# A new order of weights, tiles and projection units in the lead of an attention and feed-forward kernel

### What is the reference?

```python
def attn(x, Wq, bq, Wk, bk, Wv, bv, Wp, bp):      # x: (4, 4096, 1024) f32, 16 heads of 64
    q, k, v = heads(x @ Wq + bq), heads(x @ Wk + bk), heads(x @ Wv + bv)
    att = q @ k.T / sqrt(64)                        # causal, and every 4th key is masked out
    att = softmax(where(mask, att, -inf))
    return merge(att @ v) @ Wp + bp
def ffn(x, W, b, logits, u):                        # one of 8 matrices is chosen
    idx = argmax(log_softmax(logits) - log(-log(u)))
    return x @ W[idx] + b[idx]
x = x + layernorm(attn(layernorm(x)))
x = x + layernorm(ffn(layernorm(x)))
```

### Which lines change?

The order of the lead's units changes: all of group 0's keys but two stand ahead of the fourth tile, group 0's values stand ahead of the queries, and tiles 6 to 9 come behind the keys of group 1. The key weights are loaded in halves of 512 whole rows (`load_rows`) instead of halves of 512 columns, so the first key unit waits for each half on the way through its eight matmuls. The value weights are loaded second and the query weights third. Tiles 3 to 5 wait for the first half of the key weights, 6 to 9 for the first half of the value weights, and 10 on for the first half of the query weights. The small constants are issued ahead of tile 3, and the model of time in `make_order` gets other arrival times.

```diff
 def lead_units():
-    v = [("V", g, sc, eh) for g in (0, 1) for sc in range(3) for eh in range(2)]
-    out = t[:3] + k0[:2] + t[3:4] + k0[2:4] + t[4:5] + k0[4:6] + t[5:6] + k0[6:]
-    out += k1[:1] + t[6:7] + k1[1:3] + t[7:8] + k1[3:4] + [("N", "K", 0, 0)] + k1[4:5] + t[8:9] + k1[5:7] + t[9:]
-    out += k1[7:] + [("N", "K", 0, 1)] + q[:4] + [("N", "K", 1, 0)] + q[4:] + [("N", "K", 1, 1)]
-    out += v[:2] + [("N", "Q", 0, 0)] + v[2:5] + [("N", "Q", 0, 1)] + v[5:8] + [("C", 0)] + v[8:]
+    v0, v1 = [[("V", g, sc, eh) for sc in range(3) for eh in range(2)] for g in (0, 1)]
+    nk, nq = [("N", "K", g, h) for g in range(2) for h in range(2)], [("N", "Q", 0, h) for h in range(2)]
+    out = t[:3] + k0[:6] + t[3:4] + k0[6:] + t[4:6] + k1[:5] + nk[:1] + k1[5:] + nk[1:2]
+    out += t[6:7] + v0[:2] + t[7:8] + nk[2:3] + v0[2:4] + t[8:9] + nk[3:] + v0[4:5] + t[9:] + v0[5:]
+    out += q + v1[:1] + nq[:1] + v1[1:3] + nq[1:] + v1[3:5] + [("C", 0)] + v1[5:]
     return out
...
 def make_order():
-    ln = {i: 5.0 + 2.7 * i for i in range(10)}
+    ln = {i: [6.0, 8.7, 11.4, 18.5, 21.2, 23.9, 35.0, 37.7, 42.0, 45.0][i] for i in range(10)}
+    come = {("K", 0, 0): 18.0, ("V", 0, 0, 0): 36.0, ("Q", 0, 0): 53.0}
...
         if u[0] == "T":
             now = max(now, ln[u[1]] + 4.3)
+        now = max(now, come.get(u, 0.0))
...
-    ln.update({14 + i: end["V", 1, 1, 1] + 4.0 * i for i in range(6)})
+    ln.update({14 + i: end["V", 1, 1, 1] + 5.0 + 4.0 * i for i in range(6)})
...
-    sp.append((-393.5, "consts", 1))
+    sp.append((-396.5, "consts", 1))
...
-                if g == 0 and e % 4 == 0:
-                    PE.wait_ge(s_w["wk", e // 4], 16)
                 for c in range(c0, c1):
+                    if (g, e) == (0, 0) and c % 4 == 0:
+                        PE.wait_ge(s_w["wk", c // 4], 16)
                     mm = PE.matmul(ps[:, 0:384], wkb[:, c, 128 * e:128 * e + 128], fm[g % 2][:, c, :],
...
-        def load(name, dst, src, h):
-            G.dma_start(out=dst[:, :, 512 * h:512 * h + 512],
-                        in_=src[:, 512 * h:512 * h + 512].rearrange("(c p) f -> p c f", p=128)
-                        ).then_inc(s_w[name, h], 16)
...
             if kind == "weights":
-                load("wk", wkb, wk_d, 0)
-                load("wk", wkb, wk_d, 1)
+                load_rows("wk", wkb, wk_d, 0)
+                load_rows("wk", wkb, wk_d, 1)
                 G.wait_ge(s_w["wk", 1], 16)
+                load_rows("wv", wvb, wv_d, 0)
+                load_rows("wv", wvb, wv_d, 1)
+                G.wait_ge(s_w["wv", 1], 16)
                 load_rows("wq", wqb, wq_d, 0)
                 load_rows("wq", wqb, wq_d, 1)
-                G.wait_ge(s_w["wq", 0], 16)
-                load_rows("wv", wvb, wv_d, 0)
-                load_rows("wv", wvb, wv_d, 1)
...
                 if i == 3:
-                    S.wait_ge(s_lead[0], 16)
+                    S.wait_ge(s_w["wk", 0], 16)
                 if i == 6:
-                    S.wait_ge(s_w["wk", 1], 16)
+                    S.wait_ge(s_w["wv", 0], 16)
...
                 if i == 10:
-                    S.wait_ge(s_w["wq", 1], 16)
+                    S.wait_ge(s_w["wq", 0], 16)
```

### Where does the old version spend its time?

One profiled execution on the slowest core, in us unless ns is written; L12 is line 12 of the kernel. 1 busy time (PEld: TensorE's weight loads), 2 busy tenths in 40 slices (PEclk: granted clock), 3 DMA queues, 4 the chain that ended last, 5 costly groups with the idle time before them and its releaser, 6 DMA issues.

```text
span 794.6 us, 13005 instructions; the slowest of 8 cores (786.7 to 794.6 us)
## 1 busy us (share of the span) xinstructions
PE 688.0 (87%) x3764; PEld 296.2 (37%) x3764; DVE 447.4 (56%) x748; ACT 516.3 (65%) x686; POOL 115.9 (15%) x214
## 2 busy tenths in 40 slices
PE   1599897798999999999999988999999999994773
PEld 1353343343444443344434333333334333341221
DVE  5253767567662735633333232576667677674697
ACT  3353166254887787887778678887878888883011
POOL 0110022123112211111211512011011011001000
PEclk9989999899999999999999989999999999998697
DMA  9895668551643250206000446012322322323122
GB/s 209 202 175 114 160 139 168 134 116 47 146 114 87 24 125 28 55 15 119 17 14 15 63 57 174 14 41 68 88 73 74 87 81 81 92 83 114 40 58 92
DMA packets 78483, 71.60 MB, mean 90 GB/s; under 512 B 60368, under 2 KB 62672, under 8 KB 78416
## 3 DMA queue, kind: packets, MB, share of 16 engines
q1 hardware_dynamic: 71728, 59.63, 29.7%
q0 software_dynamic: 6688, 11.14, 9.0%
HBM read 60.66 MB, written 8.52 MB: 87 GB/s over the span
## 4 chain that ended last, share of the span: by engine, by line
PE 62%; issue 11%; DVE 9%; DMA 8%; ACT 6%; SPq 1%; POOL 1%; another core or an unknown queue 1%; DVEq 0%; ACTq 0%; POOLq 0%
PE yab L658 17%; PE sps L626 11%; PE pj L583 9%; PE pj L567 8%; PE pj L611 5%; PE pj L602 5%; ACT Pr L989 5%; PE pj L576 5%; DMA zb<-zscr 2%; DMA zr<-yev 2%; DMA wkb<-wk 1%; DMA xin<-xkv 1%; DVE lnst L684 1%; DVE lnst L685 1%; DVE Vsb L707 1%
## 5 line engine op out<-in xcount | busy, mean ns | idle before, releaser
L989 ACT ACTIVATE Pr<-sps,negc 128x1024 bf16<-128x1024 f32 (+1 forms) x416 | 430.0, 1079 | 123.8 <-PE sps L628 116.3
L658 PE MATMUL yab<-Pr,Vsb 128*65 128x512 bf16 (+2 forms) x960 | 209.5, 346 | 6.6 <-DVE yev L786 3.9
L1034 POOL TENSOR_TENSOR Pr<-Pr,mk_sb 128x172 bf16<-128x172 bf16 x192 | 100.0, 540 | 537.5 <-ACT Pr L989 537.4
L626 PE MATMUL sps<-QY,Ksb 64*128 64x512 bf16 (+2 forms) x480 | 135.2, 347 | 16.9 <-ACT Pr L989 11.2
L628 PE MATMUL sps<-QY,Ksb 64*128 64x512 bf16 (+2 forms) x480 | 136.5, 350 | 0.0
L658 PEld LDWEIGHTS yab<-Pr,Vsb 128*65 128x65 bf16 x960 | 100.6, 112 | 89.3 <-issue 15.5
L602 PE MATMUL pj<-wpb,QY 128*128 128x512 bf16 x256 | 69.4, 403 | 16.2 <-DVE QY L797 10.9
L626 PEld LDWEIGHTS sps<-QY,Ksb 64*128 64x128 bf16 x480 | 35.2, 93 | 116.0 <-issue 108.3
L707 DVE TENSOR_TENSOR Vsb<-pj,bvb 128x512 bf16<-128x512 f32 x48 | 33.1, 691 | 65.6 <-PE pj L583 54.0
L576 PE MATMUL pj<-fmQ,wqb 128*128 128x512 bf16 x256 | 60.6, 380 | 2.0 <-ACT QY L972 1.2
L567 PE MATMUL pj<-fmA,wkb 128*128 128x384 bf16 x256 | 51.5, 345 | 11.5 <-DMA wkb<-wk 4.8
(11 more groups left out here) (90 smaller groups left out, 626.6 us busy)
## 6 DMA issues: line engine op xcount, KB each, us to landing
xin<-xkv SPq DMA_DIRECT2D x21, 512.0 KB, 4.9
zb<-zscr SPq DMA_DIRECT2D x32, 256.0 KB, 3.7
xr<-xq SPq DMA_DIRECT2D x16, 512.0 KB, 3.9
out<-xr SPq DMA_DIRECT2D x16, 512.0 KB, 2.7
xin<-xq SPq DMA_DIRECT2D x12, 512.0 KB, 5.0
wkb<-wk POOLq DMA_DIRECT2D x2, 1024.0 KB, 14.3
wqb<-wq POOLq DMA_DIRECT2D x2, 1024.0 KB, 18.7
wvb<-wv POOLq DMA_DIRECT2D x2, 1024.0 KB, 17.5
```

Of the source, the lines that this page charges most:

```text
L626: PE.matmul(sps[s % 2][:, 0, off:off + w], Ksb[0:64, g, hp, kc:kc + 128], QY[0:64, t, hp, n0:n0 + w], start=True, stop=True, tile_position ...
L658: mm = PE.matmul(yab[0:65, 512 * hd + n0:512 * hd + n0 + w], Vsb[:, c, 65 * h:65 * h + 65], Pr[:, s % 4, hd, off:off + w], start=first, st ...
L989: A.activation(out=Pr[:, s % 4, :, 0:wide], in_=sps[s % 2][:, :, 0:wide], func=AF.Exp, bias=negc[:, k:k + 1], scale=0.125).then_inc(s_exp, 1)
L1034: op = G.tensor_tensor(out=view, in0=view, in1=mk[:, j:j + 1, :].broadcast_to([128, 2, BAND]), op=ALU.mult)
```

### How long did it take before?

| what | value |
|---|---|
| median of 3 runs | 796.28 us (795.51 to 801.43) |
| profiled execution, its own time | 795.83 us |
| span of its slowest core | 794.6 us |
| TensorE matmul busy in the span | 688.0 us (87%) |
| ScalarE busy | 516.3 us (65%) |
| VectorE busy | 447.4 us (56%) |
| GpSimd busy | 115.9 us (15%) |
| TensorE busy from 0 to 30 us | 10.68 us |
| TensorE busy from 30 to 60 us | 22.18 us |
| TensorE busy from 60 to 101 us | 36.42 us |
| TensorE busy from 101 to 160 us | 49.10 us |

### Did it help?

Run time went up by 0.66%.

| what | before | changed |
|---|---|---|
| median, runs taken side by side | 798.87 us | 802.99 us |
| ratio to before, 95% interval | 1 | 1.0066 (1.0042 to 1.009) |
| profiled execution, its own time | 795.83 us | 801.4 us |
| span of its slowest core | 794.6 us (core 1) | 800.1 us (core 7) |
| first scores, mean of 8 cores | 102.6 us | 99.1 us |

The change makes the kernel slower by 0.66%, some 5 us: the means of the ten runs of each, 803.6 and 798.3 us, lie 5.3 us apart, the medians 4.1 us. The lead itself became shorter: the first scores start 3.5 us earlier. But the work right behind them, the query projection of stage 1, starts 4.1 us later. The means are worked out from each core's timeline.

What follows compares the result with a forecast made beforehand. TensorE was taken as bound by arrival in the first 101 us. Saving 9.6 us and adding 2.5 us ends the lead near 94 us, but the tile chain leaves about 4 us: 796.3 - 4 = 792 us, range 785 to 798.

Steps and rivals of the forecast that it cites:

- What bounds the lead, and what goes: First 101 us: TensorE bound by arrival; waits of 1.28 and 5.82 us and 2.5 us of slow clock go, 9.6 us.
- The later start: First key unit: needs all key weights instead of half their columns, so it starts an estimated 2.5 us later.
- The end of the query units: Last query unit before stage 1: 74.6 - 9.6 + 2.5 + 10.6 = 78 us, with six value units now ahead.
- The chain of four tiles: Last query unit to next queries: 20 us instead of 22, with fewer VectorE evictions; next queries start near 98 us.
- The reason for the chain: Before stage 1: fmQ comes free for the four next query tiles only when the last query unit ends, 78 us.
- The passing on: Stages after the lead: unchanged, should pass on the 3.5 to 4 us kept, 796.3 - 4 = 792 us.
- The other side: Lead: key weights 6 us later, query end near 82 us, slow clock 2.5 us; about 799 us, no own chance given.

### Why was the prediction wrong?

The forecast was a gain of some 4 us; the kernel became some 5 us slower. The main cause: the first query unit of stage 1 starts 4.1 us later, at 107.2 instead of 103.1 us in the mean of eight cores, although the first scores are ready 3.5 us earlier. Between them TensorE waits 7 to 8 us for the four query tiles of stage 1. Their transposes can go out only behind the last query unit of stage 0, and that unit now ends at 84.5 instead of 76.1 us. With the statistics, roots and normalizations of these four tiles moved forward in the queues of VectorE and ScalarE, and all else as changed, the wait was gone, the unit started at 100.3 us, and the ratio to the kernel before went from 1.0066 (1.0042 to 1.009) to 0.9972 (0.9935 to 1.0008). So it is shown that the loss lies in this wait.

Point by point:

- **What bounds the lead, and what goes** was right in kind. The forecast took away the waits for the second half of the key weights and for the seventh tile and a spell of slow clock, 9.6 us on the core that it read. The waits went. From the first key unit to the first query unit the kernel took 38.4 us before (22.6 to 61.1) and 42.1 us after (28.5 to 70.6); less 10.6 us for the value units that were put between, that is 31.5 us, so 6.9 us were saved. The changed kernel has new waits of its own there: on every core 1.76 us for ScalarE's copies of the fifth and sixth transposed tile and 1.45 us for a value eviction; and a wait of 0.55 us for a key eviction grows to as much as 1.75 us, where that eviction stands in ScalarE's queue behind the root of the late seventh tile.
- **The later start**, put at 2.5 us, was 5.9 us (28.5 against 22.6). This term was an estimate without a row under it. It is not a cause of the loss by itself: with whole rows as the only change the first key unit went on as late, at 28.3 us, and the kernel ran at 0.9943 (0.992 to 0.9965) of the time before.
- **The end of the query units** is the step that failed. The forecast had 78 us, from rows of core 1; it was 82.9 us on that core and 84.5 us in the mean of the eight. Of the 4.8 us on core 1, 3.4 are the later start and 2.5 the smaller saving (7.1 us there); 1.1 us go off again, since the query units ran through in 13.98 us instead of 15.07.
- **The chain of four tiles**, put at 20 us because VectorE has fewer evictions behind the queries, took 22.7 us (84.5 to 107.2), no less than the 22 us of before. So the errors add up: 98 us forecast for the next queries, 107.2 measured.
- **The reason for the chain** was only half right. The forecast said that the chain starts when `fmQ` comes free, with the end of the last query unit. The first transpose was issued 5.5 us after that in the changed kernel, and 5.1 us after it before, since the tile's root and normalization stand in the queues of ScalarE and VectorE behind evictions of query and value units and other work. With the tiles moved forward in both queues the first transpose was issued 0.1 us after the last query unit, and the last one 11.7 us after it instead of 18.3. The Trainium skill says, on the page "TensorE: Matmul & The Clock Gate", section "Architectural detail: the array is 16× 32×32, not 1× 128×128", that the queues of ScalarE and VectorE are strictly first in, first out. The trace agrees: on core 7 of the changed kernel VectorE idled 5.05 us for a value eviction, to 88.14 us, with the statistics of the second tile, which had landed by about 75 us, next in the queue.
- **The passing on** held: 4.1 us at the start of stage 1 became 5.3 us at the end, and the interval of the ratio, 3.4 to 7.2 us of 798 us, does not tell the two apart. The other runs agree (times by their ratios, of 798 us). With whole rows alone stage 1 started 4.5 us earlier and the kernel took 4.6 us less than before; with the four tiles moved forward, 2.7 and 2.2 us less; with four of the value units back behind the queries, 3.2 us later and 2.2 us more. None of these three has the wait before stage 1. The kernels that have it lost more than they started late: 5.6 us late and 6.5 us lost with tiles 3 to 5 behind the key weights, 8.9 and 12.5 us with the columns back. The lower clock behind the wait can be a part of it, 18 matmuls in 5.55 instead of 4.06 us on core 7 of the changed kernel; the rest is not traced.
- **The other side** was named, with the late key weights, the later query end and the lower clock, and priced at 799 us, 0.4% above the 796.3 us that the forecast began from. It is what happened, at 0.66%; the last query unit ended later than this rival had it too, at 84.5 instead of 82 us.

Of the parts of the change, whole rows alone gain 0.57%. The changed kernel with the columns put back lost 1.56% (1.0131 to 1.0181): so without the rows the new order of units, tiles and later weights is a loss. With four of the six value units put back behind the queries the changed kernel took 1.0028 (1.0005 to 1.0051) of the time before. Which of these orders costs how much was not taken apart further.

### What carries over to other kernels?

When units change places, follow each unit's last reader: a buffer or queue slot that waits for it starts the next stage's chain, and the work left behind that unit has to be longer than the chain. Six units fewer behind the queries turned a hidden chain of 22 us into a wait of 7 us. And where an engine's queue is sorted by a model of time, work that waits for a late load or for another engine holds up the work behind it, as the root of a late tile held up a key eviction here; such places are worth looking for, on every engine of the chain, before a load is moved.

### What did the runs show of the hardware?

Two row halves of a weight matrix (512 rows of 1024) went out on GpSimd's queue within 1.76 us, while the second of two column halves (1024 runs of 512) stood for 19.99 us and went out at 22.69 us, when TensorE had just gone on with the first half (22.51 us); either way a half is 1024 KB in the tile. What holds the second back was not tried. TensorE's granted clock was 0.71 in the 5.5 us behind the wait of 7.14 us and 1.00 in the 5 us after that. In the kernel before it was 0.51 from 40.0 to 45.2 us on core 1, behind the wait of 5.82 us for the seventh tile.
